# Last stage: row numbers two groups ahead, outputs counted by parity, gathers behind both output halves

**Trace summary.** The page is one execution under the profiler, slowest core; times in us unless marked ns, Lnnn a source line. Parts: engine busy times, 40 slices in busy tenths (PEclk is TensorE's granted clock), DMA queues, the critical chain, the costliest instruction groups (busy, mean ns, idle before and its releaser), DMA issues. The chain is left out here.

```text
span 4300.8 us, 69122 instructions
## 1 busy us (share of the span) xinstructions
PE 2586.3 (60%) x17108; PEld 2051.1 (48%) x17108; DVE 2542.0 (59%) x9243; ACT 2002.8 (47%) x5105; POOL 2395.7 (56%) x1739
## 2 busy tenths in 40 slices
PE   2687885666566666765677777746666666322221
PEld 1455553444456666654556555535555555222221
DVE  3466663333377777776888888856666666323332
ACT  1344443333368888873444454535555555122221
POOL 1788886666423333334555555545666665266665
PEclk8899987888889998888988889977777778555555
DMA  8776764545466666644444444434444443122221
GB/s 292 174 166 157 165 159 101 149 146 150 126 163 152 163 164 159 155 122 116 111 110 110 110 110 110 110 63 96 92 94 92 95 92 74 37 52 57 57 56 38
DMA packets 475394, 510.12 MB, mean 119 GB/s; under 512 B 277164, under 2 KB 387020, under 8 KB 460141
## 3 DMA queue, kind: packets, MB, share of 16 engines
q1 hardware_dynamic: 220866, 410.45, 33.2%
q0 software_dynamic: 254400, 98.38, 14.9%
HBM read 247.29 MB, written 261.26 MB: 118 GB/s over the span
## 5 line engine op out<-in xcount | busy, mean ns | idle before, releaser
L1397 ACT ACTIVATE all_xb<-all_xb,l_bias,l_rstd 125x128 f32<-125x128 f32 x1600 | 658.8, 482 | 358.9 <-DVE l_bias L1538 358.2
L1208 POOL DMA_INDIRECT l_ga<-table,l_ids x500 | 608.9, 1218 | 307.5 <-issue 249.5
L1222 POOL DMA_INDIRECT table<-l_sums,l_rows x200 | 401.6, 2008 | 571.3 <-issue 374.4
L1397 ACT ACTIVATE l_xo<-l_xo,l_bias,l_rstd 125x128 f32<-125x128 f32 x800 | 329.4, 482 | 384.9 <-DVE l_bias L1538 384.8
L1331 PE MATMUL pm<-all_row,all_ones 128*125 128x512 bf16 x600 | 278.4, 464 | 310.7 <-ACT l_xT L1389 229.8
L1411 ACT ACTIVATE l_logv<-l_mv,all_eps 125x4 f32<-125x4 f32 x600 | 171.0, 285 | 487.1 <-DVE l_mv L1571 486.4
L1222 POOL DMA_INDIRECT table<-l_sums,l_lidx x100 | 199.6, 1996 | 327.9 <-issue 270.3
L1389 ACT COPY l_xT<-pt 128x500 f32<-128x500 f32 x575 | 321.1, 577 | 94.0 <-PE pt L1308 85.0
L1566 DVE BATCH_NORM_STATS2 l_st<-all_xb 125x6 f32<-125x128 f32 x1600 | 347.8, 280 | 0.0
L316 PE MATMUL pa<-l_msg,l_same 125*125 125x132 bf16 x800 | 203.9, 272 | 159.6 <-POOL l_rest L304 142.6
L1571 DVE BATCH_NORM_AGGREGATE l_mv<-l_st 125x2 f32<-125x6 f32 x2400 | 229.2, 158 | 118.2 <-DVE l_st L1566 73.7
(11 more groups left out here) (233 smaller groups left out, 6883.6 us busy)
## 6 DMA issues: line engine op xcount, KB each, us to landing
table<-all_zero SPq DMA_DIRECT2D x100, 1031.2 KB, 6.9
l_xs<-state SPq DMA_DIRECT2D x100, 448.0 KB
state<-l_xo SPq DMA_DIRECT2D x75, 448.0 KB
hidden<-p_dhid SPq DMA_DIRECT2D x100, 250.0 KB
all_hb<-hidden SPq DMA_DIRECT2D x100, 250.0 KB
p_dx<-in_x SPq DMA_DIRECT2D x25, 896.0 KB
all_xb<-in_x SPq DMA_DIRECT2D x100, 224.0 KB
out<-all_xb SPq DMA_DIRECT2D x100, 224.0 KB
```

The costliest lines, as they stand in the source:

```text
L1208: pool.indirect_dma_start(out=ga[par][:, k, :], out_offset=None, in_=m.table[phase - 1][:, :], in_offset=index(ids[par][:, k:k + 1].bitcas ...
L1222: pool.indirect_dma_start(out=m.table[phase][:, :], out_offset=index(at), in_=sums[par][:, j, :], in_offset=None, compute_op=ALU.add).then ...
L1397: last = nc.scalar.activation(o[:, j, :], o[:, j, :], ACT.Identity, bias=bias[:, n, j:j + 1], scale=rstd[:, n, j:j + 1])
```

**Starting point.**

| what | before |
|---|---|
| median of three runs | 4304.19 us |
| profiled execution, its own time | 4302.51 us |
| span of its trace | 4300.8 us |
| GpSimd busy (POOL) | 2395.7 us, 56% of the span |
| VectorE busy (DVE) | 2542.0 us, 59% |
| POOL busy in the last five of 40 slices, tenths | 6 5 2 6 6 |
| DVE busy in the same slices | 2 3 3 2 3 |
| ACT busy in the same slices | 1 2 2 2 2 |
| PE busy in the same slices | 2 2 2 2 1 |
| first output issued in the last stage | 3757.56 us |
| last output issued | 4295.11 us |

**Task.**

```python
mask = jax.nn.sigmoid(h @ W2 + b2)[:, 0]
seg_sum = jax.ops.segment_sum(mask, row, num_segments=n)
w = mask / (seg_sum[row] + 1e-09)
agg = jax.ops.segment_sum(w[:, None] * xn, row, num_segments=n)
deg = jax.ops.segment_sum(jnp.ones_like(mask), row, num_segments=n)
out_emb = jnp.where((deg > 0)[:, None], 0.5 * x + 0.5 * agg, x)
return jax.nn.relu(out_emb @ Wl + bl)
...
x = _layernorm(x + _L3_gnn_ref(...), axis=-1)
```

**Patch.** The row numbers are loaded with the other inputs of a group, two groups ahead, once `own` of two groups before is made. `own` now holds the indices of both ends, copied or worked out by VectorE, so `rows` is free early. The outputs count on one semaphore for even and one for odd groups. No wait stands between the two output halves of one group; the first half of a group still waits for all outputs of the group before. The gather of group g + 2 is issued after both halves of group g - 1, and waits for `prepare` of group g in place of its last product. SyncE's wait for the normalized rows is left out in this stage.

```diff
-            own = [sb(f"own{i}", [P, T], U32) for i in range(2)]
+            own = [sb(f"own{i}", [P, 2 * T], U32) for i in range(2)]
...
+        written = [pool_sem(f"written{i}") for i in range(2)] if phase == 4 else None
...
+                if phase == 4:
+                    if not (isinstance(g, int) and g < 2):
+                        until(own_done, g - 1)
+                    for e in range(2):
+                        sp.dma_start(rows[par][:, T * e:T * (e + 1)], whole(m.lead[e], g)).then_inc(rows_in[par], 16)
...
-                if phase == 2:
+                if phase in (2, 4):
                     return
                 if not (isinstance(g, int) and g < 2):
-                    until(summed, (128 if phase == 4 else 64) * (g - 1))
-                for e in range(2 if phase == 4 else 1):
-                    sp.dma_start(rows[par][:, T * e:T * (e + 1)], whole(m.lead[e], g)).then_inc(rows_in[par], 16)
+                    until(summed, 64 * (g - 1))
+                sp.dma_start(rows[par][:, 0:T], whole(m.lead[0], g)).then_inc(rows_in[par], 16)
...
-                until(x_done, count(normed, ("end", 1), g))
                 if phase < 4:
+                    until(x_done, count(normed, ("end", 1), g))
...
                 if not (isinstance(g, int) and g < 2):
-                    pool.wait_ge(mm_read, read(("end", 1), g - 2))
+                    if phase == 4:
+                        pool.wait_ge(pre_done, g - 1)
+                    else:
+                        pool.wait_ge(mm_read, read(("end", 1), g - 2))
...
                 pool.wait_ge(x_done, count(normed, ("end", e), g))
                 if e == 0:
-                    pool.wait_ge(rows_in[par], nth(ROWS, g, par))
-                else:
                     pool.wait_ge(own_done, g + 1)
-                pool.wait_ge(summed, 128 * g + 64 * e)
+                    pool.wait_ge(written[1 - par], nth(128, g - 1, 1 - par) if not isinstance(g, int) or g else 0)
                 settled(pool, pool_began)
                 for k in range(T * e, T * e + T):
-                    at = own[par][:, k - T:k - T + 1] if e else rows[par][:, k:k + 1].bitcast(U32)
-                    pool.indirect_dma_start(out=out[:, :], out_offset=index(at),
+                    pool.indirect_dma_start(out=out[:, :], out_offset=index(own[par][:, k:k + 1]),
                                             in_=xo[par][:, k, :], in_offset=None, bounds_check=N - 1,
-                                            oob_is_err=False).then_inc(summed, 16)
+                                            oob_is_err=False).then_inc(written[par], 16)
...
                     for e in range(2):
                         finals(g - 1, 1 - par, e)
-                        if more and e == 0:
-                            gather(g + 2, par, e)
+                    if more:
+                        gather(g + 2, par, 0)
...
-                    if phase == 4 and not (isinstance(g, int) and g < 2):
-                        dve.wait_ge(summed, 128 * (g - 1))
+                    if phase == 4:
+                        dve.wait_ge(written[par], nth(128, g, par) - 128)
...
-                if not (isinstance(g, int) and g < 2):
-                    dve.wait_ge(summed, 128 * (g - 1))
-                nc.vector.tensor_tensor(own[par][:, :], taken[:, 0, :], taken[:, 1, :], ALU.max).then_inc(own_done, 1)
+                dve.wait_ge(written[par], nth(128, g, par) - 128)
+                nc.vector.tensor_copy(own[par][:, 0:T], rows[par][:, 0:T])
+                nc.vector.tensor_tensor(own[par][:, T:2 * T], taken[:, 0, :], taken[:, 1, :], ALU.max
+                                        ).then_inc(own_done, 1)
```

More of the change, by code:

```diff
@@ L1276, in _ @@
                 finals(G - 1, 0, 1)
-                pool.wait_ge(summed, 128 * G)
+                pool.wait_ge(written[0], 128 * ((G + 1) // 2))
+                pool.wait_ge(written[1], 128 * (G // 2))
             else:
```

**Predicted.** GpSimd's indirect DMA issue was taken to bound the last stage. Of 192 us of stops, 87 must stay and 105 can go; less waits that stay, 97 us off gives 4207 us, range 4198 to 4226.

**Effect.** The kernel now needs 2.2% less time.

The kernel after takes 4204.51 us (median of four runs, 4199.1 to 4208.94), the kernel before beside it 4303.39 us. The ratio is 0.9775, with a 95% interval from 0.9761 to 0.9789: 98.9 us, or 2.2%, less.

The account below looks back on a forecast made before the run.

Parts of the forecast that it names:

- the tail: Last three groups of the last stage, with no gather between them; about 8 us of the forecast saving came from there.
- The stop for the landing: GpSimd waits 2.76 us per group until the previous group's second output half has landed; gather issue of 6 us hides it.
- The stop for the ids: GpSimd waits 2.23 us per group until row ids for the next gather are in; ids get some 9 us more.
- 105 us that could go: GpSimd's stops from 3757 us to the end, 192 us in 289 gaps, less 87 us that must stay.
- two landing waits that stay: In the three last groups, with no gather between them, GpSimd still waits twice for outputs to land, about 2.8 us each.
- a few us for late loads: Allowance in the last stage: some ends of a load or an x that comes late may keep a few us more.
- The way to slower: Without pauses GpSimd's queue pushes back in the last stage: issues last 2.0 us, kernel 4427 us; chance of slower 0.03.

**Why the prediction was right.**

The main cause: GpSimd bounds the last stage by issuing 288 indirect DMAs, 200 outputs and 88 gathers, at about 1.51 us each, and the change took away nearly all of the time in which it issued nothing. Its idle time in the stage fell from 192.5 to 93.1 us, and the stage from 537.55 to 438.10 us. The order of GpSimd's instructions does this alone: the kernel before with only the gather moved behind both output halves, and without the wait between the halves, took 4204.40 us and 438.98 us in the stage.

**What bounds the stage.** The prediction took twelve issues, 18.2 us, as the floor of a group against 22.27 us measured, and expected the group to come down to it. It took 18.11 us after. No other engine came up as the next bound: VectorE, busy 41% of the stage where it was 31%, waits 138.9 us in 23 waits for outputs to land, and that reaches GpSimd at one place in the tail only.

**The stop for the landing.** The prediction said that the landing passes behind the gather's 6 us of issue. It does: GpSimd's 2.76 us became 0.30. About 1 us of such a stop comes behind the landing, before GpSimd issues again, and that went with it. With the gather alone put back between the halves the kernel took 4259.73 us and the stage 54.75 us more, 2.49 us in each of 22 groups. The Trainium skill, "DMA: Bandwidth & Descriptors", section "Anatomy of one DMA — SWDGE (gpsimd) path", says that the fixed cost of such a DMA is dominated by completion latency, not setup. The trace before leans the same way, less strongly: of 2.9 us (median) from the start of an output's issue to its landing, the issue takes 1.2 us, and movement and completion, which no row parts, the other 1.7. The page's fit, 2.0 us plus bytes over 436e3, would make about 2.1 us of one output's 64,000 bytes, an estimate from that page; the trace has 2.9 us for the outputs of the second half and 3.1 for those of the first, and the measurement decides.

**The stop for the ids.** The prediction said that the ids get some 9 us more. They got 10.3 in the group looked at: 13.0 us from request to use instead of 2.7. It put this stop down to the order and to the late row numbers together. Here the runs say more than it did: under either remedy without the other the stop is gone, and the second then adds nothing to that. With the new order and the row numbers late, the kernel took 4206.07 us and the stage 438.55 us. With the gather back between the halves and the row numbers ahead, no gather waited over 0.3 us: the chain from a group's last output to the request for the ids was 2.45 us shorter than before, and the stop had been 1.77 us above the 0.30. That run kept the rest of the change too, so for the row numbers as the sole edit this is argued and not run.

**The wait between the halves.** The new order needs the second half freed from it. With that wait alone put back, the kernel took 4275.63 us and the stage 66.8 us more. In the kernel before the wait was there but cost little, since the gather stood between the halves; only its last three groups paid for it, 3 times 2.8 us above the 0.30. These 8.3 us match the 8 us that the prediction gave to the tail.

**The sum.** Foreseen were 105 us that could go, two landing waits that stay, and a few us for late loads: 97 us off, 4207 us. The other form that it gives for this, 22 times 4.1 and 8 us, makes 98. By the waits of the two traces, 37.2 us went ahead of gathers, 53.7 us ahead of the first outputs of 22 groups, 8.3 us between the halves of the three tail groups, and 0.3 us in the two stops that stay: 99.5 us, where the totals of the waits give 99.4. The two stops left measure 2.92 and 2.79 us, where 2.8 was foreseen. The allowance of a few us for late loads was not needed, so the stage came out 2.4 us shorter than foreseen. That the whole time lies as near, 4204.51 us against 4207, is in part luck: four runs of this kernel spread over 10 us, and the execution in the trace came to the last stage 5.2 us later than the one before the change.

**The way to slower.** If the queue had pushed back, an issue would have lasted 2.0 us, as the accumulating scatters of an earlier stage do. An output's issue lasted 1.199 us on the mean, and no gap over 0.31 us stood between the issues from 3756.62 to 4171.83 us. The prediction's reason against it, the pace of 1.5 us between the old stops, held without the stops too.

**What to carry to other kernels.**

Where one engine bounds a stage by issuing and waits for the landing of its own DMAs, first write its instructions in the order in which each wait has the longest issue work between it and what it waits for. Two edits to that order did here what looked like a rework of loads, index tiles and counters. A stop at the end of a chain can be ended by shortening the chain or by giving it more time; run each remedy alone before the second is built, and expect no sum of the two. When idle time on the bounding engine is added up, subtract what stands ahead of every instruction (here 0.30 us, 87 of 192.5 us) before it is called removable: what was left then, less 5 us for the two stops that stayed in the tail, came out about 1 us from what was measured.

**What the hardware showed beside that.**

GpSimd held 1.51 us per indirect DMA for 415 us on end, from 3756.62 to 4171.83 us, with no sign of a full queue, while the outputs, the gathers and SyncE's loads of 448 KB moved at once. From 3770 to 4170 us the 16 DMA engines of the core were busy 29% of the time and moved 67 GB/s, against 24% and 55 GB/s before.

A stop is longer than what is left of the landing when it begins: of 2.9 us to landing the issue itself has taken 1.2, and yet the stops before were mostly 2.5 to 2.8 us long. In the kernel after with the gather put back between the halves, VectorE and GpSimd wait for the same outputs. VectorE goes on at 4010.48, 2.83 us after the last of them began to issue, and GpSimd's next output begins at 4011.38, 0.90 us after that; over 23 groups GpSimd comes 0.95 us later than VectorE (median). So about 1 us of each stop of 2.5 to 3.0 us is GpSimd's way back to issuing. What it consists of was not tried.

The stop for a landing is not one number. It was 2.5 to 2.8 us behind a second half in most groups of the kernel before and 2.99 us on the mean behind a first half, with the wait between the halves put back. In the trace before, the outputs by `rows` took 3.1 us (median) to land and those by `own` 2.9. What makes the two differ was not tried.

The time at which the last stage began lay between 3757.5 and 3764.1 us in the six traces, though nothing ahead of it was edited. So the length of the stage parts the experiments more finely than the whole time does: the three kernels with the new order lie within 0.9 us of each other by it, in one trace each.
